# Layer blocks with rows loaded once, tables in three parts, floor and Newton steps on GpSimd and the residual in the output projection's bank; a first stage with other load pieces and two feature blocks

### Which function is being tuned?

```python
h = layernorm(x) * (1 + ca) + sa
x = x + ga * first_attention(h)     # linear attention, 16 heads of 8, 64 random features, two softmaxes
h = layernorm(x) * (1 + cb) + sb
x = x + gb * layers(h)              # 6 layers, attention and feed-forward
# each of the 6 layers; shift_tokens moves the upper 64 columns down by one row
def attn_layer(x):                  # called with shift_tokens(x), + x after it
    q, k, v = split(x @ Wqkv)       # 16 heads of 64
    q, k = l2norm(q) * q_scale, l2norm(k) * k_scale     # sqrt of a sum of squares, floor 1e-12
    q = q * cos * scale + rotate_half(q) * sin * scale  # k alike, with 1/scale
    return local_attention(q, k, v) @ Wo     # softmax over the own window of 32 keys and the one before
def ffn_layer(x):                   # called with shift_tokens(x), + x after it
    xn = (x - mean) / sqrt(var + 1e-5) * g + bln
    a, gate = split(xn @ W1 + b1)   # 341 columns each
    return a * gelu(gate) @ W2 + b2
```

### What does the change do?

In the layers: the rows (q and k scales, b2) of all six layers are loaded once into one buffer instead of once a layer; a layer's rope tables are built in three parts, one a turn; the floor of the sum of squares and the Newton step move from VectorE to GpSimd, where the step is four operations instead of three. The carry, output projection and shift matmuls now write one bank, 64 columns beside 64, the residual is added there, and statistics and xn are each one operation on that bank. The mask matmul is its own step ahead of the scores. One half of the copy of xT moves from ScalarE to VectorE. The rings have four and four banks, and the lists have another order. In the first stage: the weights come in other pieces, of the features only the two blocks of 64 rows by 512 columns that are not zero, with the rest of them set to zero by VectorE, and the lists have another order.

```diff
-            sp.dma_start(att[:, A_K:A_RF], a["att"][:, A_K:A_RF]).then_inc(in_w, 16)
-            sp.dma_start(att[:, A_RF:], a["att"][:, A_RF:]).then_inc(in_rf, 16)
+            sp.dma_start(att[:, A_K:A_ROWS], a["att"][:, A_K:A_ROWS]).then_inc(in_w, 16)
+            for c in range(2):
+                own, cols = slice(64 * c, 64 * c + 64), slice(A_RF + c * HALF, A_RF + (c + 1) * HALF)
+                sp.dma_start(att[own, cols], a["att"][own, cols]).then_inc(in_rf[c], 16)
+            sp.dma_start(att[:, A_ROWS:A_RF], a["att"][:, A_ROWS:A_RF]).then_inc(in_rows, 16)
+            sp.dma_start(att[:, A_V:], a["att"][:, A_V:]).then_inc(in_vo, 16)
             sp.dma_start(brow[:], a["brow"].partition_broadcast(P)).then_inc(in_b, 16)
             sp.dma_start(consts[:, C_SHIFT:], a["consts"][:, C_SHIFT:]).then_inc(in_c, 16)
             load_qkv(sp, a, big, sems, 0)
+            sp.dma_start(big["rows"][:, 0], a["rows"][0].partition_broadcast(P)).then_inc(sems["ld_rows"], 16)
             load_small(sp, a, big, sems, 0)
             load_qkv(sp, a, big, sems, 1)
+            sp.dma_start(big["rows"][:, 1:], a["rows"][1:].partition_broadcast(P)).then_inc(sems["ld_rest"], 16)
 
         @block.gpsimd
...
                 if kind == "stats":
+                    for j in range(2):
+                        nc.vector.memset(w0bd[64 * (1 - j):64 * (1 - j) + 64, j * HALF:(j + 1) * HALF], 0.0).then_inc(rf_zeroed, 1)
...
                     if kind == "k_logits":
                         tr.emptied(pe, "proj_k", t // 2)
-                        pe.wait_ge(in_rf, 16)
+                        pe.wait_ge(rf_zeroed, c + 1)
+                        pe.wait_ge(in_rf[c], 16)
                     else:
                         tr.emptied(pe, "proj_q", 0)
...
 def load_small(sp, a, big, sems, l):
...
-    sp.dma_start(big["rows"][:, b], a["rows"][l].partition_broadcast(P)).then_inc(sems["ld_rows"], 16)
...
-
-    pool.wait_ge(sems["ld_rows"], 16 * (l + 1))
+def rows_in(eng, sems, l):
+
+    eng.wait_ge(sems["ld_rest" if l > 0 else "ld_rows"], 16)
+
+
+def rope_tables(nc, pool, big, sems, l, parts=range(4)):
+
+    rows_in(pool, sems, l)
     rot = big["consts"][:, C_ROT:].rearrange("p (i t d) -> p i t d", i=4, t=OWN)
-    for i in range(4):
+    for i in parts:
         nc.gpsimd.tensor_tensor(big["tab"][:, l % 2, i], rot[:, i],
-                                over_heads(big["rows"][:, l % 2, i * DH:(i + 1) * DH], OWN), ALU.mult)\
+                                over_heads(big["rows"][:, l, i * DH:(i + 1) * DH], OWN), ALU.mult)\
             .then_inc(sems["tab_ready"], 1)
 
 
...
 TURN = {
     "tensor": [
-        ("x_turn", 0, 0), ("v", 1, 0), ("qk", 0, 1), ("qk", 0, 0), ("probs", 2, 1), ("qk", 0, 2), ("values", 2, 0),
-        ("rope", 1, 2), ("values", 2, 1), ("out_w", 2, 0), ("rope", 1, 3), ("out_w2", 2, 0), ("qk", 0, 3),
-        ("f_shift", 2, 0), ("v", 0, 1), ("scores", 1, 1), ("f_turn", 2, 0), ("rope", 0, 1), ("rope", 0, 0),
-        ("gate", 2, 0), ("value", 2, 0), ("scores", 0, 0), ("down", 2, 0), ("probs", 1, 0),
+        ("x_turn", 0, 0), ("rope", 1, 0), ("rope", 1, 1), ("qk", 0, 0), ("qk", 0, 1), ("probs", 2, 1), ("out_w", 2, 0),
+        ("scores", 1, 0), ("values", 2, 1), ("qk", 0, 3), ("rope", 1, 2), ("out_w2", 2, 0), ("rope", 1, 3),
+        ("mask", 1, 1), ("f_shift", 2, 0), ("qk", 0, 2), ("scores", 1, 1), ("f_turn", 2, 0), ("probs", 1, 0),
+        ("v", 0, 0), ("gate", 2, 0), ("mask", 0, 0), ("value", 2, 0), ("v", 0, 1), ("down", 2, 0), ("values", 1, 0),
     ],
     "scalar": [
-        ("x_turn", 0, 0), ("probs", 2, 0), ("root", 1, 1), ("qk", 0, 1), ("qk", 0, 0), ("v", 1, 0), ("probs", 2, 1),
-        ("values", 2, 0), ("rope", 1, 2), ("values", 2, 1), ("root", 0, 0), ("rope", 1, 3), ("exp", 1, 0),
-        ("qk", 0, 3), ("qk", 0, 2), ("v", 0, 1), ("f_turn", 2, 0), ("rope", 0, 1), ("rope", 0, 0), ("gate", 2, 0),
-        ("exp", 1, 1),
+        ("x_turn", 0, 0), ("rope", 1, 0), ("rope", 1, 1), ("qk", 0, 0), ("root", 1, 1), ("qk", 0, 1), ("probs", 2, 1),
+        ("values", 2, 1), ("exp", 1, 0), ("rope", 1, 2), ("qk", 0, 3), ("rope", 1, 3), ("root", 0, 0), ("qk", 0, 2),
+        ("f_turn", 2, 0), ("probs", 1, 0), ("v", 0, 0), ("gate", 2, 0), ("exp", 1, 1), ("v", 0, 1), ("values", 1, 0),
     ],
     "vector": [
-        ("sum", 2, 1), ("rotate", 1, 3), ("newton", 1, 1), ("max", 1, 0), ("rotate", 0, 1), ("norm", 0, 0),
-        ("rotate", 0, 0), ("floor", 0, 0), ("shift", 1, 0), ("out_w", 2, 0), ("newton", 0, 0), ("f_stats", 2, 0),
-        ("sum", 1, 0), ("f_apply", 2, 0), ("norm", 0, 1), ("max", 1, 1), ("rotate", 0, 2), ("value", 2, 0),
-        ("shift", 1, 1), ("down", 2, 0), ("floor", 0, 1),
+        ("x_turn", 0, 0), ("rotate", 1, 2), ("rotate", 0, 0), ("max", 1, 0), ("shift", 1, 0), ("norm", 0, 0),
+        ("sum", 1, 0), ("out_w", 2, 0), ("f_stats", 2, 0), ("f_apply", 2, 0), ("rotate", 0, 1), ("max", 1, 1),
+        ("rotate", 0, 3), ("shift", 1, 1), ("value", 2, 0), ("norm", 0, 1), ("down", 2, 0), ("sum", 1, 1),
     ],
     "gpsimd": [
-        ("over", 2, 1), ("scale", 1, 2), ("rope_add", 1, 3), ("scale", 1, 3), ("rope_add", 0, 1), ("rope_add", 0, 0),
-        ("scale", 0, 1), ("f_root", 2, 0), ("scale", 0, 0), ("x1b", 2, 0), ("over", 1, 0), ("rope_add", 0, 2),
-        ("tables", 0, 0),
+        ("over", 2, 1), ("floor", 1, 1), ("rope_add", 1, 2), ("xb", 2, 0), ("newton", 1, 1), ("scale", 1, 2),
+        ("scale", 1, 3), ("tables", 0, 0), ("rope_add", 0, 0), ("floor", 0, 0), ("over", 1, 0), ("f_root", 2, 0),
+        ("newton", 0, 0), ("rope_add", 0, 1), ("scale", 0, 0), ("scale", 0, 1), ("rope_add", 0, 3),
     ],
     "sync": [
-        ("move_v", 1, 0), ("load_w", 1, 0), ("load_small", -1, 0),
+        ("load_w", 1, 0), ("load_small", 0, 0), ("move_v", 0, 0),
     ],
...
         oT = sb("oT", [P, 2, HP, P])
-        x1w, x1b = sb("x1w", [P, 2, D]), sb("x1b", [P, D])
-        stats, mv, ve, frs = sb("stats2", [P, 2, 6]), sb("mv2", [P, 2]), sb("ve2", [P, 1]), sb("frs", [P, 1])
+        x1w, xb, x1b = sb("x1w", [P, 2, D // 2]), sb("xb", [P, 2, D // 2]), sb("x1b", [P, 2, D])
+        stats, mv, ve, frs = sb("stats2", [P, 6]), sb("mv2", [P, 2]), sb("ve2", [P, 1]), sb("frs", [P, 1])
         xn, xnT = sb("xn", [P, D]), sb("xnT", [P, P])
...
-        hold = Ring(sem("hold_full"), [sem(f"hold_read{i}") for i in range(5)], [psum(f"pH{i}") for i in range(5)],
-                    ("qk", "scores"), PE_ORDER)
-
-        tr = Ring(sem("tr_full"), [sem(f"tr_read{i}") for i in range(3)], [psum(f"pT{i}") for i in range(3)],
-                  ("x_turn", "v", "rope", "probs", "values", "out_w", "f_shift", "f_turn", "gate", "value", "down"),
+        hold = Ring(sem("hold_full"), [sem(f"hold_read{i}") for i in range(4)], [psum(f"pH{i}") for i in range(4)],
+                    ("qk", "mask"), PE_ORDER, closed_by=(("mask", "scores"),))
+
+        tr = Ring(sem("tr_full"), [sem(f"tr_read{i}") for i in range(4)], [psum(f"pT{i}") for i in range(4)],
+                  ("x_turn", "v", "rope", "probs", "values", "out_w", "f_turn", "gate", "value", "down"),
                   PE_ORDER, closed_by=(("out_w", "out_w2"),))
 
         tab_ready = sems["tab_ready"]
         sq_ready, norm_done = sig("sq_ready", 4), sig("norm_done", 2)
...
+        TABLE_PARTS = [(0, 1), (2,), (3,)]
...
                     nc.gpsimd.tensor_tensor(ts[:, h, j], u1[:, h, j], u2[:, h, j], ALU.add).then_inc(added[i], 1)
+                elif kind == "xb":
+
+                    if m < OWN:
+                        pool.wait_ge(xr_ready, m + 1)
+                    x_made(pool, m - OWN)
+                    x1b_ready.wait(pool, m - 2)
+                    rows_in(pool, sems, l)
+                    nc.gpsimd.tensor_tensor(xb[:, m % 2], xr[:, t, 64:D], rows[:, l, 4 * DH + 64:], ALU.add)\
+                        .then_inc(xb_ready[0], 1)
+                elif kind == "floor":
+                    norm_done.wait(pool, m, i)
+                    rooted.wait(pool, m - 1, i)
+                    nc.gpsimd.tensor_scalar(sf[:, i], ss[:, i], NORM_FLOOR2, None, ALU.max).then_inc(floored[i], 1)
+                elif kind == "newton":
+
+                    rooted.wait(pool, m, i)
+                    nc.gpsimd.tensor_tensor(nt[:, i], sf[:, i], r0[:, i], ALU.mult).then_inc(newton_a[i], 1)
+                    newton_a.wait(pool, m, i)
+                    nc.gpsimd.tensor_tensor(nt[:, i], nt[:, i], r0[:, i], ALU.mult).then_inc(newton_b[i], 1)
+                    newton_b.wait(pool, m, i)
+                    nc.gpsimd.tensor_scalar(nt[:, i], nt[:, i], -0.5 * ROOT_GAIN * ROOT_GAIN, 1.5, ALU.mult, ALU.add)                        .then_inc(newton_c[i], 1)
+                    newton_c.wait(pool, m, i)
+                    nc.gpsimd.tensor_tensor(rs[:, i], nt[:, i], r0[:, i], ALU.mult).then_inc(rs_ready[i], 1)
                 elif kind == "scale":
                     h, j = divmod(i, 2)
...
```

(124 more changed lines are left out.)

68 lines of the change are left out of this document (35 added, 33 removed).

### Where does the old version spend its time?

One profiled execution on the slowest core, in us unless ns is written; L12 is line 12 of the kernel. 1 busy time (PEld: TensorE's weight loads), 2 busy tenths in 40 slices (PEclk: granted clock), 3 DMA queues, 4 the chain that ended last, 5 costly groups with the idle time before them and its releaser, 6 DMA issues.

```text
span 405.3 us, 11109 instructions; the slowest of 8 cores (401.6 to 405.3 us)
## 1 busy us (share of the span) xinstructions
PE 364.7 (90%) x3886; PEld 261.6 (65%) x3886; DVE 319.9 (79%) x743; ACT 318.1 (79%) x620; POOL 259.2 (64%) x282
## 2 busy tenths in 40 slices
PE   3998758899999999999999999999999999998764
PEld 2555334577766767776776767676777667676653
DVE  3594658889888898888888888988898888888422
ACT  1575245889889898989898898989898898988641
POOL 5993247678665778476785758785767757584210
PEclk9999678999999999999999999999999999999986
DMA  8920002561522613544316235144353213131300
GB/s 214 343 102 1 2 2 50 131 155 35 174 85 72 185 41 81 175 99 150 84 44 202 65 71 174 37 98 164 92 160 74 53 41 72 35 87 46 74 8 7
DMA packets 18199, 38.33 MB, mean 95 GB/s; under 512 B 4960, under 2 KB 6496, under 8 KB 17376
## 3 DMA queue, kind: packets, MB, share of 16 engines
q1 hardware_dynamic: 18144, 37.61, 33.6%
HBM read 19.31 MB, written 0.20 MB: 48 GB/s over the span
## 4 chain that ended last, share of the span: by engine, by line
PE 65%; DVE 9%; issue 8%; POOL 6%; ACT 1%; DVEq 0%; POOLq 0%
PE pH L1086 13%; PE pT L1136 9%; PE pT L1149 8%; PE pT L1095 8%; PE pT L1174 6%; PE pH L1109 5%; PE pT L1119 4%; PE pT L1184 4%; PE pT L1086 3%; POOL ts L820 3%; DVE den L1006 2%; POOL ts L814 2%; DVE xn L1031 1%; PE pT L1167 1%; PE pT L1079 1%
## 5 line engine op out<-in xcount | busy, mean ns | idle before, releaser
L814 POOL TENSOR_TENSOR ts<-u 128x512 f32<-128x512 f32 x72 | 91.2, 1276 | 39.6 <-DVE u L984 39.6
L820 POOL TENSOR_TENSOR ts<-ts,rs 128x512 f32<-128x512 f32 x72 | 75.0, 1043 | 42.8 <-DVE rs L974 40.2
L1086 PE MATMUL pH<-w,xT 128*128 128x512 f32 x144 | 74.7, 626 | 0.6 <-ACT xT L866 0.6
L826 POOL TENSOR_TENSOR pr<-pr,den 128x512 f32<-128x512 f32 x36 | 37.6, 1046 | 30.0 <-DVE den L1009 30.0
L873 ACT ACTIVATE sq<-pH 128x512 f32<-128x512 f32 x72 | 39.3, 594 | 16.7 <-PE pH L1086 16.3
L981 DVE TENSOR_TENSOR u<-pH,tab 128x512 f32<-128x512 f32 x72 | 48.8, 678 | 4.4 <-ACT sq L873 4.4
L1109 PEld LDWEIGHTS pH<-kT,qBD 128*64 128x64 f32 x1152 | 37.3, 140 | 18.9 <-issue 10.9
L984 DVE TENSOR_TENSOR u<-pH,tab 128x512 f32<-128x512 f32 x72 | 48.8, 677 | 0.0
L1136 PEld LDWEIGHTS pT<-pBD,vp 128*64 128x64 f32 x1152 | 37.4, 141 | 15.5 <-issue 15.5
L856 ACT ACT_TABLE_LOAD x35 | 44.9, 1283 | 0.6
L1095 PE MATMUL pT<-consts,ts 128*128 128x128 f32 x288 | 41.6, 277 | 3.9 <-POOL ts L820 3.9
(11 more groups left out here) (164 smaller groups left out, 665.2 us busy)
## 6 DMA issues: line engine op xcount, KB each, us to landing
vp<-vb SPq DMA_DIRECT2D x276, 64.0 KB, 2.0
w<-in_Wqkv SPq DMA_DIRECT2D x6, 1536.0 KB, 6.5
ffn<-in_ffn SPq DMA_DIRECT2D x6, 537.0 KB, 6.8
wo<-in_Wo SPq DMA_DIRECT2D x6, 512.0 KB, 5.8
rows<-in_rows SPq DMA_DIRECT2D x6, 192.0 KB, 4.7
att<-in_att SPq DMA_DIRECT2D x1, 640.0 KB, 7.6
consts<-in_consts SPq DMA_DIRECT2D x1, 576.0 KB, 9.0
att<-in_att SPq DMA_DIRECT2D x1, 384.0 KB, 5.7
```

The source lines that it names most:

```text
L814: nc.gpsimd.tensor_tensor(ts[:, h, j], u1[:, h, j], u2[:, h, j], ALU.add).then_inc(added[i], 1)
L820: nc.gpsimd.tensor_tensor(part, part, bcast(rs[:, h, 8 * j:8 * j + 8], DH), ALU.mult)\
L1086: nc.tensor.matmul(ring.bank(kind, m, i)[:], xT[:, l % 2, t * P:(t + 1) * P], w[:, l % 2, c * HALF:(c + 1) * HALF], start=True, stop=True) ...
```

### How fast was the old version?

| | before |
|---|---|
| device time, median of 3 (us) | 407.37 (405.65 to 408.8) |
| profiled execution: its time (us) | 407.06 |
| profiled execution: span of the slowest core (us) | 405.3 |
| TensorE matmul busy | 364.7 us, 90% |
| VectorE busy | 319.9 us, 79% |
| ScalarE busy | 318.1 us, 79% |
| GpSimd busy | 259.2 us, 64% |
| chain that ended last, by engine | TensorE 65%, VectorE 9%, issue 8%, GpSimd 6% |
| read from memory | 19.31 MB |

### What was predicted before the run?

TensorE was taken to set the pace in the layers, its matmuls running 17.97 of 18.45 us a turn, so only idle time and the stages around could be won: 407.4 - 6.8 - 1.5 + 1 = 400 us, range 390 to 409.

### Faster or slower?

The edit saved 2.6% of the run time.

| | before | after |
|---|---|---|
| device time, median of 4 (us) | 407.44 (405.65 to 408.8) | 396.46 (395.69 to 397.52) |
| ratio to before, 95% interval | 1 | 0.9735 (0.9691 to 0.9779) |
| profiled execution: span of the slowest core (us) | 405.3 | 393.9 |
| VectorE busy (us) | 319.9 | 288.3 |
| GpSimd busy (us) | 259.2 | 295.3 |

A forecast was written before the change was run, and what follows sets the result against it.

The forecast's parts named there:

- The step that failed: Layers: residual in the output projection's bank removes TensorE's 0.48 us wait for xn; 0.4 us for 17 turns, 6.8 us.
- Its reason: Layers, chain to xn: first half of xn, read from SBUF, takes 0.92 us; one operation from PSUM saves about that.
- The first stage: Before the layers: loads ahead of the key logits shrink by 655 KB; 1.5 us counted as gain.
- the 2.2 counted for the loads: Before the layers: 655 KB less to load at 294 GB/s, 2.2 us.
- the next limit: Before the layers: VectorE and GpSimd limit next after the loads, so 1.5 us counted instead of 2.2.
- GpSimd's own cost: Layers: ten small operations a turn at 0.55 us raise GpSimd to 17.6 us busy, norms come later; 1 us taken off.
- The rival: Layers: GpSimd's serial steps delay the scaled rows, each turn grows 0.5 us, giving 415 us; chance of slower 0.12.

### Why the prediction came out as it did

**The time.** 400 us was forecast, with 390 to 409; it is 396.46. The direction and the range held. The sum reached them with one term that the whole change gave but not the part it was credited to, one that did not come, one that was too dear, and one stage left out.

**The main cause.** The gain comes from the new order of the engines' lists together with the floor and Newton steps of the q and k norms on GpSimd. Neither paid alone at the places tried, as these kernels show:

| | floor and Newton on VectorE | on GpSimd |
|---|---|---|
| lists of before | 407.4 us | 425.4 us |
| lists of after | 414.0 us (417.0 with the residual's low half in SBUF) | 396.5 us |

The lower row holds more than the lists: four and four banks, the mask as its own step, half of a copy on VectorE, the tables in parts, the rows loaded once, the new first stage and the upper half of the residual in the bank came with them and were not parted from them.

With the steps on VectorE the new lists fail at two waits. The larger comes from the floor, a small operation from SBUF that is held up beside GpSimd's long ones in front of the residual. It took 0.48 to 1.05 us in 13 turns, and TensorE waited 0.22 us less than that each time; where it took 0.17, TensorE did not wait. The second wait, 0.36 us a turn, for the input of the down projection, was not traced to its cause. With the steps on GpSimd the old lists fail since the root of the feed-forward's norm stands behind them and a scaling: TensorE waited 1.42 us a turn for xn, the normalized rows of the feed-forward, instead of 0.52, and a turn grew by the same 0.90. Together, no such operation stands in front of what TensorE waits for. Its wait for xn falls to 0.05 us and a turn from 18.41 to 17.92 us. The 3.7 us won as the pipeline fills go the same way, though they were not traced: that stage took 44.4 us after, 44.5 with the low half in SBUF, but 48.4 with the steps on VectorE and 51.8 in the old lists with the steps on GpSimd.

**The step that failed: removing TensorE's 0.48 us wait for xn was to give 0.4 us a turn, 6.8 us, through the residual in the output projection's bank.** In the whole change the wait did go, and a turn fell by 0.49 us. But the bank does not give that. Put alone into the kernel before, it took 406.3 us, ratio 0.9989. With the softmax reduction moved behind xn besides, the wait was wholly gone and the kernel took 405.3 us: 2.2 us, a third of the term. And in the kernel after, with the bank form taken back for the low half, the ratio stayed at 0.9739. Two things ate the term. In the old lists the wait moved on to xnT, the transpose's copy, which stands behind ScalarE's table load: the transpose held TensorE 0.58 us a turn less, the gate and value matmuls behind it 0.35 more, and the turn was 0.23 us shorter, at 18.18. And the last two turns took 3.3 us longer with the bank alone and 2.4 with both, in the mean of the cores: TensorE's granted clock fell to 0.50 before the last transpose of xn on 15 of the 16 cores of these two kernels, and on one of eight in the kernel before. In the new order two other groups stand between the transpose and the gate, and gate and value hold TensorE 1.33 us, as before the change. A wait at the bottleneck engine was counted as time to be had, without asking what the engine would meet next.

**Its reason was half right.** The 0.92 us of the first half of xn was put down to its source. The same operation from SBUF takes 0.315 us in the new order, and from the bank it takes 0.38 us even beside a GpSimd operation of 1.04. It was slow as it both read SBUF and ran beside a long GpSimd operation, and taking away either of the two frees it: reading the bank is one way, another order of the lists the other.

**The first stage: 1.5 us forecast, 0.3 us lost.** The loads did shrink and the key logits began 2.45 us earlier, mean of eight cores, close to the 2.2 counted for the loads. But GpSimd sets the end there, and 1.9 us of gate operations had been put ahead of the work that the sums wait for. Put back, they brought the first transpose from 44.4 to 42.5 us and the time to 394.6 us. The prediction had named GpSimd as the next limit, and yet counted most of the gain.

**GpSimd's own cost: 1 us taken off, from ten steps at 0.55 us.** The steps take 0.20 to 0.25 us each, so GpSimd is busy 15.2 us of a turn, not 17.6. The forecast was too dear for their size. The rival, that they delay the norms so that each turn grows, did happen, at 19.32 us a turn and 425.4 us, but only in the old lists. (Its 0.5 us a turn over 17 turns makes 415.9 us, not 415.)

**Missing:** the 3.7 us at the layers' entry, not in the sum at all. Without it the time would have been 400.2 us, just the forecast, and that would have been luck: two misses cancel, as the layers gave 7.7 us where 6.8 less 1 was counted, and the first stage gave nothing where 1.5 was.

**Left open:** what each of the parts that came with the new lists is worth; why the clock falls earlier in some kernels; and the places of the moved steps. For each mixed kernel one placement was tried; a better one may exist.

### What carries over to other kernels?

Where each engine works its list in order, a moved operation and the order around it are one change: test each half by itself before you credit either part. Before you count a wait of the bottleneck engine as gain, find the wait that comes next behind it. And look at what the neighbour is doing when a small operation takes several times its usual time, before you blame its operands.

### What did the runs show of the hardware?

- VectorE's `tensor_scalar` from SBUF to SBUF ended when GpSimd's operation did: 0.92 us against 0.315 for 128 by 64 numbers, 1.03 against 0.17 for 128 by 16. The form from PSUM took 0.38 to 0.41 us for 128 by 128, also beside a GpSimd operation of 1.04 us.
- For 128 by 16 numbers GpSimd is little slower than VectorE: 0.22 us an operation against 0.17 to 0.19. The root by `pow` of 128 numbers costs it 0.55 to 0.57 us.
- 32 matmuls of 64 columns (the values) took TensorE 0.93 us straight behind 32 others of the kind (the scores), and 1.08 us behind wide ones, group end less group end. The new list has one such pair in a turn.
- The granted clock falls to 0.50, the lower of its two levels (1.2 and 2.4 GHz), in some stretches of the last turns, and not at the same time on every core. In the kernel before with the bank form, with and without the reduction moved, the last two turns took 32.2 us on the core where it did not fall, 33.3 to 33.7 with one such stretch and 34.6 to 34.9 with two (37.5 on one core).
